# One fused attention and expert kernel: a down product one turn later, and keys, queries and values prepared inside the first attention tiles

## The edit

In the expert loop, the down product of block s-3 is issued ahead of the transposes of block s-2; before, the down product of block s-2 was the last operation of turn s. The loop has one turn more. Before the tiles, the plan of batches 4 to 7 is scaled on VectorE. The keys of batches 0 to 3 lie in two banks (1 and 5), and VectorE makes only the masked keys of batches 0 and 1 ahead of the tiles; those of 2 and 3 follow in tiles 1 to 4. The late queries' product goes to bank 6, and two of its four masked copies on ScalarE are made after the first exponential. The late keys' and values' products stand between the scores of tiles 0 and 1 on TensorE. The copy of the late keys moves to tile 0 on VectorE, and that of the late values from ScalarE to VectorE in tile 4.

```diff
-        def copy_v(half):
-
-            nc.scalar.copy(v9[:, 0, HB * half:HB * half + HB, :, 0:HD],
-                           bank[7 if half else 4][:].rearrange("p (b h d) -> p b h d", b=HB, h=H)).then_inc(v_ready[half], 1)
+        def v_copies(half):
+
+            return (v9[:, 0, HB * half:HB * half + HB, :, 0:HD],
+                    bank[7 if half else 4][:].rearrange("p (b h d) -> p b h d", b=HB, h=H))
...
# ScalarE
-            act.wait_ge(vcol_ready, 1)
-            act.wait_ge(plan_mm, B)
-            for b in range(HB):
-                nc.scalar.activation(planT[:, HB + b, :], bank[6][:, P * b:P * b + P], ACT.Copy,
-                                     scale=vcol[:, HB + b:HB + b + 1]).then_inc(plan2_ready, 1)
-
+            def queries(half, q):
+
+                nc.scalar.activation(qT_group[:, q, HB * half:HB * half + HB, :], bank[6 * half][:], ACT.Identity,
+                                     bias=bias_q[:, q:q + 1], scale=quadrant[:, q:q + 1]).then_inc(qk_act, 1)
...
-            for half in range(2):
-                act.wait_ge(proj_mm, 3 * half + 1)
-                for q in range(G):
-                    nc.scalar.activation(qT_group[:, q, HB * half:HB * half + HB, :], bank[2 * half][:], ACT.Identity,
-                                         bias=bias_q[:, q:q + 1], scale=quadrant[:, q:q + 1]).then_inc(qk_act, 1)
-                act.wait_ge(proj_mm, 3 * half + 3)
-                act.wait_ge(const2_made, 3)
-                copy_v(half)
-
+            act.wait_ge(proj_mm, 1)
+            for q in range(G):
+                queries(0, q)
+            act.wait_ge(proj_mm, 3)
+            act.wait_ge(const2_made, 3)
+            nc.scalar.copy(*v_copies(0)).then_inc(v_ready[0], 1)
+            act.wait_ge(proj_mm, 4)
+            for q in range(G // 2):
+                queries(1, q)
...
                 nc.scalar.activation(probs[:, t % 2], shifted[:, t % 2], ACT.Exp).then_inc(prob_done, 1)
+                if t == 0:
+                    for q in range(G // 2, G):
+                        queries(1, q)
...
# TensorE
-            for half in range(2):
-                bs = slice(HB * half, HB * half + HB)
-                pe.wait_ge((plan_ready, plan2_ready)[half], HB)
-                mm(bank[2 * half][:], wqT_sb[:], planT[:, bs, :], start=True, stop=True).then_inc(proj_mm, 1)
-                mm(bank[2 * half + 1][:], wkT_sb[:], planT[:, bs, :], start=True, stop=True).then_inc(proj_mm, 1)
+            def values(half):
+
                 for b in range(HB * half, HB * half + HB):
                     last = mm(bank[7 if half else 4][:, P * (b % HB):P * (b % HB) + P], planT[:, b, :], wvT_sb[:],
                               start=True, stop=True)
                 last.then_inc(proj_mm, 1)
+
+            pe.wait_ge(plan_ready, HB)
+            mm(bank[0][:], wqT_sb[:], planT[:, 0:HB, :], start=True, stop=True).then_inc(proj_mm, 1)
+            mm(bank[1][:, 0:2 * P], wkT_sb[:], planT[:, 0:2, :], start=True, stop=True)
+            mm(bank[5][:, 0:2 * P], wkT_sb[:], planT[:, 2:HB, :], start=True, stop=True).then_inc(proj_mm, 1)
+            values(0)
+            pe.wait_ge(plan2_ready, HB)
+            mm(bank[6][:], wqT_sb[:], planT[:, HB:B, :], start=True, stop=True).then_inc(proj_mm, 1)
...
             scores(0)
+            mm(bank[3][:], wkT_sb[:], planT[:, HB:B, :], start=True, stop=True).then_inc(proj_mm, 1)
+            values(1)
             scores(1)
...
-            for s in range(BLOCKS + 2):
+            for s in range(BLOCKS + 3):
...
+                j = s - 3
+                if j >= 0:
+                    pe.wait_ge(hmidT_ready, j + 1)
+                    if j >= 1:
+                        pe.wait_ge(block_out_ready, j)
+                    for ch in range(FC):
+                        last = mm(bank[7][:, 0:P], hmidT[:, j % 2, P * ch:P * ch + P],
+                                  down_sb[:, bass.ds(expert_of[j], 1), ch, :], start=(ch == 0), stop=(ch == FC - 1))
+                    last.then_inc(down_mm, 1)
                 j = s - 2
-                if j >= 0:
+                if 0 <= j < BLOCKS:
                     pe.wait_ge(hmid_ready, j + 1)
...
-                j = s - 2
-                if j >= 0:
-                    pe.wait_ge(hmidT_ready, j + 1)
-                    if j >= 1:
-                        pe.wait_ge(block_out_ready, j)
-                    for ch in range(FC):
-                        last = mm(bank[7][:, 0:P], hmidT[:, j % 2, P * ch:P * ch + P],
-                                  down_sb[:, bass.ds(expert_of[j], 1), ch, :], start=(ch == 0), stop=(ch == FC - 1))
-                    last.then_inc(down_mm, 1)
...
# VectorE
+            dve.wait_ge(plan_mm, B)
+            for b in range(HB):
+                v.tensor_scalar(planT[:, HB + b, :], bank[6][:, P * b:P * b + P],
+                                vcol[:, HB + b:HB + b + 1], None, ALU.mult).then_inc(plan2_ready, 1)
...
+            def keys(hh, b0):
+                v.tensor_scalar(kT_head[:, hh, b0:b0 + 2, :], bank[5 if b0 else 1][:, 0:2 * P], quad[:, hh:hh + 1],
+                                bias_k[:, hh:hh + 1], ALU.mult, ALU.add).then_inc(k_dve, 1)
+
             for hh in range(HG):
-                v.tensor_scalar(kT_head[:, hh, 0:HB, :], bank[1][:], quad[:, hh:hh + 1],
-                                bias_k[:, hh:hh + 1], ALU.mult, ALU.add).then_inc(k_dve, 1)
-
-            dve.wait_ge(proj_mm, 5)
-            v.tensor_copy(kT_rest, bank[3][:].rearrange("p (b t) -> p b t", b=HB)).then_inc(k_rest, 1)
+                keys(hh, 0)
...
                 row_max(t)
+                if 1 <= t <= HG:
+                    keys(t - 1, 2)
...
                 shift(t)
+                if t == 0:
+                    dve.wait_ge(proj_mm, 5)
+                    v.tensor_copy(kT_rest, bank[3][:].rearrange("p (b t) -> p b t", b=HB)).then_inc(k_rest, 1)
+                if t == HG:
+                    dve.wait_ge(proj_mm, 6)
+                    dve.wait_ge(const2_made, 3)
+                    v.tensor_copy(*v_copies(1)).then_inc(v_ready[1], 1)
```

More of the change, by code:

```diff
@@ L646, in _ @@
                 shared_silu(k)
-            for s in range(BLOCKS + 1):
+            for s in range(BLOCKS + 2):
                 j = s
@@ L655, in _ @@
                                          scale=block_rows[:, j, P:P + 1]).then_inc(silu_done, 1)
-                j = s - 1
+                j = s - 2
                 if j >= 0:
@@ L715, in scores @@
                     pe.wait_ge(k_dve, HG)
+                if t == 2 * G:
+                    pe.wait_ge(k_dve, 2 * HG)
                 if t == HB * G:
@@ L724, in transposes @@
                 pe.wait_ge(prob_done, t + 1)
-                if t == 0:
-                    pe.wait_ge(qk_act, 2 * G)
-                elif t == 1:
+                if t == 1:
                     pe.wait_ge(k_rest, 1)
```

## What the kernel has to compute

```python
# 31 Sinkhorn steps give u, v; the plan is the input of attention
P = u * K * jnp.swapaxes(v, -2, -1)
x = x + attn(P, Wq, bq, Wk, bk, Wv, bv, Wo, bo)        # 16 heads of 8
def attn(x, ...):
    Q, K, V = (x @ W.T + b for each of q, k, v)
    scores = einsum('bhqd,bhkd->bhqk', Q, K) / sqrt(8)
    return einsum('bhqk,bhkd->bhqd', softmax(scores), V) @ Wo.T + bo
# experts: every row is given to its best expert
hmid = silu(xe @ gate[e]) * (xe @ up[e])
routed = hmid @ down[e]
```

## Baseline

| | |
|---|---|
| median of three runs | 229.22 us (229.16 to 229.51) |
| the profiled execution, own time | 229.4 us |
| its span in the profile | 227.3 us |
| TensorE / VectorE / ScalarE / GpSimd busy | 169.3 / 161.7 / 97.8 / 134.4 us |
| granted clock of TensorE | 0.99 |

### One profiled run, no edit

The page is one execution under the profiler, slowest core; times in us unless marked ns, Lnnn a source line. Parts: engine busy times, 40 slices in busy tenths (PEclk is TensorE's granted clock), DMA queues, the critical chain, the costliest instruction groups (busy, mean ns, idle before and its releaser), DMA issues.

```text
span 227.3 us, 7270 instructions
## 1 busy us (share of the span) xinstructions
PE 169.3 (74%) x2347; PEld 129.8 (57%) x2347; DVE 161.7 (71%) x558; ACT 97.8 (43%) x262; POOL 134.4 (59%) x290
## 2 busy tenths in 40 slices
PE   0426666666666666649999999999999896999980
PEld 0325555555555555547556667667677584666660
DVE  0776666667666667673898999999888675666650
ACT  3660000000000000024989999999975621333330
POOL 7253333333333333368848889999996640678774
PEclk9999999999999999999999999999999999999996
DMA  5792213999930000000000000000000116534333
GB/s 138 217 405 72 36 35 37 156 207 210 209 68 0 0 0 0 0 1 4 1 0 0 3 0 0 3 0 4 1 3 12 47 38 158 122 34 39 35 27 30
DMA packets 19597, 13.39 MB, mean 59 GB/s; under 512 B 1536, under 2 KB 19200, under 8 KB 19328
## 3 DMA queue, kind: packets, MB, share of 16 engines
q1 hardware_dynamic: 16640, 11.44, 22.9%
q0 software_dynamic: 2416, 1.52, 5.5%
q10 hardware_dynamic: 528, 0.26, 0.4%
HBM read 6.45 MB, written 7.75 MB: 62 GB/s over the span
## 4 chain that ended last, share of the span: by engine, by line
PE 39%; issue 27%; POOL 15%; DVE 6%; POOLq 4%; DMA 4%; ACT 1%; SPq 1%; DVEq 0%; ACTq 0%
PE bank L721 12%; PE bank L732 6%; PE bank L961 4%; POOL u_diff L412 3%; POOL u_now L410 3%; POOL u_diff L414 3%; PE bank L936 3%; PE bank L747 3%; DVE hmidT L1258 3%; POOL u_prev L419 3%; DMA slot_rows_dram<-rows,slot 2%; PE bank L697 2%; POOLq L408 2%; PE bank L946 2%; DMA modT_sb<-modT_dram 1%
## 5 line engine op out<-in xcount | busy, mean ns | idle before, releaser
L480 POOL TENSOR_TENSOR probsT<-probsT 128x512 f16<-128x512 f32 x32 | 37.1, 1161 | 6.6 <-ACT probsT L310 6.4
L682 PE MATMUL bank<-inv,kr 128*128 128x1 bf16 (+1 forms) x744 | 24.8, 166 | 21.1 <-DVE inv L1025 17.0
L552 ACT ACTIVATE moved_each<-bank 128x8 f32<-128x8 f32 x31 | 5.5, 177 | 75.1 <-PE bank L691 75.1
L682 PEld LDWEIGHTS bank<-inv,kr 128*128 128x128 bf16 x744 | 22.2, 104 | 23.7 <-DVE inv L1025 19.6
L310 ACT ACTIVATE probsT<-bank 128x512 f16<-128x512 f32 x64 | 34.9, 612 | 0.0
L721 PE MATMUL bank<-kT_head,qT_group 128*128 128x512 f32 x64 | 33.6, 610 | 0.7 <-DVE shifted L1071 0.7
L410 POOL TENSOR_TENSOR u_now<-r_sb,inv 128x8 f32<-128x8 f32 x31 | 7.2, 232 | 44.3 <-DVE inv L1025 39.7
L522 POOL DMA_INDIRECT out_dram<-block_out,block_rows x15 | 23.3, 1555 | 16.1 <-ACT block_out L659 15.2
L732 PEld LDWEIGHTS bank<-ident,probs 128*128 128x128 f32 x128 | 15.8, 141 | 16.5 <-issue 10.7
L1028 DVE TENSOR_TENSOR inv<-inv 128x8 f32<-128x8 f32 x124 | 21.4, 172 | 4.3
L1020 DVE TENSOR_TENSOR_SCAN sums<-bank,floor 128x32 f32<-128x32 f32 x62 | 13.8, 223 | 14.7 <-PE bank L682 14.7
(11 more groups left out here) (187 smaller groups left out, 347.9 us busy)
## 6 DMA issues: line engine op xcount, KB each, us to landing
slot_rows_dram<-block_rows SPq DMA_DIRECT2D x8, 520.0 KB, 12.0
gu_sb<-gate_up_dram SPq DMA_DIRECT2D x1, 2304.0 KB, 10.2
down_sb<-down_dram SPq DMA_DIRECT2D x1, 1152.0 KB, 12.4
block_rows<-slot_rows_dram SPq DMA_DIRECT2D x15, 65.0 KB, 2.0
out_dram<-zero_row_dram SPq DMA_DIRECT2D x1, 960.0 KB, 36.5
out_dram<-y_sb SPq DMA_DIRECT2D x2, 256.0 KB, 2.4
slot_rows_dram<-block_rows SPq DMA_DIRECT2D x1, 455.0 KB, 10.2
x_sb<-x_dram SPq DMA_DIRECT2D x1, 256.0 KB, 4.0
```

What stands on the lines that cost most here:

```text
L480: g.tensor_tensor(probsT16[:, t % RING, 1], probsT[:, t % RING], probsT16[:, t % RING, 0], ALU.subtract).then_inc(split_done, 1)
L682: last = mm(out[:, COLS * b:COLS * b + PARTS - k], upper(matrix[:, k, b, :]), upper(inv[:, side, 0:PARTS - k, b:b + 1]).rearrange("p k b - ...
```

## Measured

Slower: a run takes 0.59% more time than it did.

| | before | changed |
|---|---|---|
| median, 18 runs each | 229.50 us | 230.81 us |
| ratio, 95% interval | | 1.0059 (1.0036 to 1.0082) |
| the profiled execution, own time | 229.4 us | 230.98 us |
| its span in the profile | 227.3 us | 228.9 us |

The kernel became slower by 1.3 us. From the two traces the span can be cut at the same events: the last commit of the Sinkhorn loop (the copy that keeps its result), the first and the last row maximum, the first and the last scatter.

A forecast was written before the change was run, and what follows sets the result against it. VectorE, nearly full, was taken to bound the early attention tiles and GpSimd's scatter the expert loop. Attention's +1.05 us and the loop's -1.75 us made -0.7 us together: 228.5 us, range 227.2 to 230.0 us.

The forecast's parts named there:

- The first row maximum comes 1.05 us earlier: Handover into attention: with half-width keys VectorE is done near 110.1, the queries decide, and first scores come about 1.05 us earlier.
- Keys and two copies inside the tiles cost 3.1 + 0.4 - 1.4 = 2.1 us of VectorE's time: Attention tiles: 3.1 us of moved VectorE work, 0.4 us stall at tile 1, perhaps 1.4 us recovered by tile 7.
- Nothing else happens in the tiles: Attention: the sum held only -1.05 + 3.1 + 0.4 - 1.4 = +1.05 us at its end, with no further term.
- The expert loop gives 1.75 us: Expert loop: GpSimd's scatter becomes the limit, -2.0 us, less 0.25 for a later first down product: -1.75 us.
- The strongest way to end slower: Attention: VectorE recovers no debt, attention ends 2.45 us late, the loop gives back 1.75: 229.9 us; chance of slower 0.22.

## Afterwards

### Why the prediction was wrong

The forecast was 228.5 us and a faster kernel; it is 230.8 us and slower by 0.6%. Main cause: one wait that the forecast didn't see. The change moved the copy of the late values from ScalarE, where it ended 4.4 us before anybody asked for it, to VectorE in tile 4. TensorE's first product with the values, in turn 2 of its loop, waits for that copy, and stood 2.42 us. With that wait put off to batch 1 the tiles took 53.56 us instead of 55.49; with the copy moved up to tile 0 they took 53.31. Both kernels were then faster than the one before, 227.9 and 227.5 us against 229.6.

- **The first row maximum comes 1.05 us earlier.** The mechanism was right in the main: with half the keys made, VectorE no longer holds the first scores back. The queries don't end last by themselves, though; both end together (keys at 110.51 us and queries at 110.36 in the first trace of the changed kernel, 109.93 and 109.94 in the second), as four half-width key operations took 1.90 us, 0.475 each and not 0.43. The two traces show a first row maximum 0.64 and 1.18 us earlier, but the time of TensorE's first query product, which lies in this stretch and which the change leaves alone, was 1.62 us before and 1.94 and 1.55 in these two. Without it the stretch took 9.50 us before, and 8.54 and 8.39 in the changed kernel: 1.0 to 1.1 us less, as forecast.
- **Keys and two copies inside the tiles cost 3.1 + 0.4 - 1.4 = 2.1 us of VectorE's time.** The net is right, partly by luck, since two of the terms miss in opposite ways. With TensorE's wait put off or met early, the tiles take 53.56 and 53.31 us against 51.26 before, 2.3 and 2.05 us more. With it put off, the row maximum of tile 5 comes 9.81 us after the first, and 7.03 before. That is a debt of 2.78 us after VectorE has already used up the 0.33 us in which it waited there before, so 3.1 us in all and not 3.5: the stall ahead of tile 1 was 0.60 us instead of 0.4, but a key operation kept the next row maximum back by only 0.33 us (tiles 2 to 4 follow at 1.65 us instead of 1.32). Of these 3.1 us some 0.8 were recovered by the last tile, not 1.4, a figure for which the forecast had shown only the 0.33 us of waiting.
- **Nothing else happens in the tiles.** This is the step that failed. The sum treated the late values copy as 0.68 us of VectorE's time and never asked who waits for it. That wait adds 1.93 us to the tiles (55.49 - 53.56), less than its own 2.42 us. Against the run with the wait put off, the row maxima lag by 2.42 us at tile 9 and by 1.92 at tile 11, where VectorE of that run has to wait 0.43 us for the scores. The trace of before has no idle time at that product, because the copy was done long before; only the source shows the wait. What made it dear is order: the scores of tile 5 stood behind the waiting product, so VectorE, and by it every later tile, was held as well. The Trainium skill, "PSUM — Partial Sum Buffer", section "Engine vs sequencer instructions", says that matmuls start and complete in program order, while a weight load can overlap them. The trace agrees: between the transposes that end at 119.40 and the product at 121.83 no matmul runs, though the scores of tile 5 need only the subtraction of tile 3, which ended at 119.43.
- **The expert loop gives 1.75 us.** Right, and slightly small: scatter starts span 26.05 us instead of 28.16 (26.2 was forecast), and the first scatter comes 0.14 us later instead of 0.25. With the new order of the loop put alone into the kernel before, the median fell by 2.2 us, from 229.59 to 227.42. The limit passed to GpSimd as foreseen; TensorE's pitch fell to 1.64 us, not 1.75, which gains nothing, because a scatter and its issue take 1.86 us.
- **The strongest way to end slower** was put at 229.9 us, by VectorE recovering nothing of its debt. The slower outcome came by another way: part of the debt was recovered, and a wait of another engine came on top.

The sum with the missed term: 228.5 + 1.9 = 230.4 us, against 230.8 measured. What stays open is about 1 us ahead of the tiles. The wait put off to batch 1 made the kernel some 3 us faster than the changed one, and the tiles hold only 1.93 us of that. 1.09 us lie between the Sinkhorn loop and the first row maximum (10.48 against 9.39 us), where TensorE's first query product took 1.10 us instead of 1.94 and the first key product 0.59 instead of 0.79. Part of this differs between executions of one program, as the 1.94 and 1.55 us show. But the medians of both runs without TensorE's wait (227.9 us over four executions, 227.5 over nine) lie 1.0 and 1.2 us lower than the gain in their tiles accounts for. Whether the rest is chance or follows from the program wasn't settled.

### What to carry to other kernels

When an operation is moved to a later place or another engine, list every wait on its semaphore first, those outside the diff too, and set the new time of its end against the time at which each waiter now arrives. A wait that the trace doesn't show may only be one that has always been met early; here 4.4 us of unseen slack turned into 2.4 us of stall. On an engine that works in order, such a wait holds all that stands behind it, so a guard belongs at the first operation that truly needs it.

### What the runs showed of the hardware

The time of TensorE's first query product after the Sinkhorn loop differed from trace to trace, from 1.10 to 1.94 us in the seven, and between two executions of the same program (1.94 and 1.55 us). These are the rows of the changed kernel and of the run with the wait at batch 1, whose programs are alike up to there:

```profile
105.55 1.94 PE L710 MATMUL bank<-planT,wqT_sb 128*128 128x512 f32 x2
```
```profile
105.45 1.10 PE L710 MATMUL bank<-planT,wqT_sb 128*128 128x512 f32 x2
```

The stretch view over 105.4 to 107.4 us (busy time and count of TensorE, its weight loads, VectorE, ScalarE and GpSimd, then the granted clock) of the same two:

```profile
105.40:107.40 2.00, 2.00 (x5) 0.97 (x5) 1.13 (x4) 0.00 (x0) 1.65 (x5) 1.00 0.00 0
```
```profile
105.40:107.40 2.00, 2.00 (x10) 1.40 (x9) 1.12 (x4) 0.76 (x2) 1.65 (x5) 1.00 0.03 8
```

The late queries' product, of the same shape, a little later in the first of the two:

```profile
109.23 1.02 PE L715 MATMUL bank<-planT,wqT_sb 128*128 128x512 f32 x2
```

TensorE is busy throughout in both, but gets through 5 matmuls in one and 10 in the other, and both show a granted clock of 1.00, the level of 2.4 GHz. Before it had come the Sinkhorn loop, nearly all of whose matmuls have one to three columns, and 3.8 us of plan products. The durations suggest that the engine still worked at the lower level in the first and already at the higher in the second. That is inferred from them alone: no clock reading here shows the lower level at this point, and no run tested another cause. The difference is 0.84 us in this product (1.94 - 1.10). The Trainium skill, "TensorE: Matmul & The Clock Gate", Part 1, says that a cold array streams at 1.2 GHz and a warm one at 2.4, and warns there that the trace's records of the gate were found unreliable. The durations here, 1.94 and 1.02 us for the same shape, agree with two rates a factor of about two apart.
